# Own memory for the query rows, and the entries of the first two batches written one at a time, in a gated cross-attention and expert kernel

## The chip, the cores and the metric

The kernel runs on one core of one Trainium2 chip. The metric is the device time of one execution in microseconds (us). The kernel before took 585.84 us in the median of three runs (584.13 to 592.4).

## The reference, cut to what matters

Four batches of 512 tokens of width 256 go through gated cross-attention with 16 heads, and then through eight experts of which each token uses two.

```
x = x + tanh(g_xattn) * (softmax(q k^T / 4) v Wo^T + bo)     q from layernorm(x), k and v from ctx
n = layernorm(x);  top2 = top_k(n gate, 2);  w = softmax(top2)
x = x + tanh(g_ffn) * sum over the two experts e of
        w_e * ((silu(n w0_e) * (n w1_e)) wo_e)               w0, w1: 256 x 512, wo: 512 x 256, e < 8
```

## The kernel before, in words

**Attention.** It runs over 4 batches x 16 slots (4 groups of four heads x 4 blocks of 128 keys), 64 slots numbered 0 to 63. In each slot TensorE makes scores (L1133), ScalarE takes two exponentials of 128 x 1024 (L668), and TensorE weighs the values (L1147). In between stand *units*: projections, row maxima (TensorE L1076, VectorE L937), the turning of outputs, the second norm, the router's choice and rank. Each unit has a due time in slots; the sorted list gives one order that TensorE, VectorE and ScalarE all follow. ScalarE and TensorE work strictly in their written order.

**Stacking.** Queries and keys are split in two fp16 parts in `nat`, and SyncE copies them into the stacked arrays `QS` and `KS` by 12 DMAs for each group of heads (`stack`, L368). For the last batch those of the fourth group are due at slot 48.05, and the first maximum of that group, which waits for them, at slot 49.7. `QS` lies in the memory of the last expert's weights, which is why the trace calls it `WE`: "WE<-nat" is a query stack, "KS<-nat" a key stack.

**Expert weights.** There are 24 parts (8 experts x w0, w1, wo), 512 KB each. GpSimd issues the load of part n + 2 after it has done part n (`low_part`, L504). ScalarE makes the high part and a scaled copy (`high_part`, L634: L638 and L640) at the slot `high_slot(n)`, and GpSimd then subtracts to get the low part (L510). Parts 0 to 20 are due at slot 1 + 5n // 2, the last at slot 51. Parts 21 to 23 belong to the expert whose memory holds `QS`: high parts at slots 54, 57 and 60, low parts at slots 56, 58 and 64, in part behind waits for the scores.

**Routing.** When a batch is ranked (unit `rank`, L801 writes the slots), GpSimd writes its entries (token and weight, 8 bytes each) into a DRAM table at their slots, by indirect DMAs of 128 entries (L531), two for each tile of 128 tokens, eight for a batch. Ranks are due at slots 29.4, 45.4 and 55.3 for batches 0, 1 and 2. GpSimd's jobs are sorted by slot, and it runs them one after another; the slot of an entry job is only its place in that order.

**Experts.** After the attention come 39 tiles of 128 rows. SyncE reads the entries of the first 16 tiles from the table once all entries of batches 0 to 2 have landed (L420 and L423); GpSimd gathers the rows (L568) once the attention is done; TensorE turns them (L1178) and multiplies; GpSimd adds the results to the output (L581). Before the first tile TensorE waits for all 24 parts.

```
def low_part(n):
    ...
    pool.wait_ge(s_w16, n + 1)
    nc.gpsimd.tensor_tensor(WE[:, e, 2 * m + 1, :], part_stage(n), WE[:, e, 2 * m, :], ...)
    pool.wait_ge(s_wsplit, n + 1)
    if n + 2 < 3 * NE:
        load_part(n + 2)
```

Of the kernel before, what the change touches and what calls it, by code (L numbers as in the profile page):

```python
# [6 lines left out]
F16 = mybir.dt.float16  # L7
I32 = mybir.dt.int32
U32 = mybir.dt.uint32
# [4 lines left out]
P = 128  # L14
EPS = 1e-5
WSCALE = 16.0
PACE = 5
MSCALE = 256.0


def program(nc, x, ctxT, g_xattn, g_ffn, wq, bq, wk, bk, wv, bv, woT, bo, gate, w0, w1, wo, out):
    TOKENS, D = x.shape
    B, _, S = ctxT.shape
    KD = D // P
    TT = S // P
    TILES = TOKENS // P
    H = 16
# [5 lines left out]
    SLOTS = NG * TT  # L33
    _, NE = gate.shape
# [14 lines left out]
    with ExitStack() as ctx:  # L49
        def sb(name, shape, dt):  # L50
            return ctx.enter_context(nc.sbuf_tensor(name, shape, dt))
# [7 lines left out]

        ident = sb("ident", [P, P], F32)  # L60
        WE = sb("WE", [P, NE, 6, KD * HID], F16)
        last_expert = WE[:, NE - 1, :, :].rearrange("p a n -> p (a n)")
        X = sb("X", [P, TILES, D], F32)
        stage = sb("stage", [P, 4, KD, D], F32)
        w32 = sb("w32", [P, 4, KD, D], F32)
# [11 lines left out]
        turned = sb("turned", [P, KD, S], F32)  # L77
        c32 = sb("c32", [P, KD, S], F32)
        nat = sb("nat", [P, 2, 2, 2, S], F16)
        QS = last_expert[:, 0:4096].rearrange("p (h s) -> p h s", h=H // 2)  # L80
        KS = sb("KS", [P, H // 2, S], F16)
        V = sb("V", [P, 2, TT, H, VW], F32)
        mx = sb("mx", [P, 2, TT, G], F32)
# [12 lines left out]
        entry = sb("entry", [P, TILES, 2, 2], I32)  # L96
# [13 lines left out]
        slot = sb("slot", [P, 2, TILES], I32)  # L110
# [36 lines left out]
        slot_d = nc.dram_tensor("entry_by_slot", (SPARE, 2), I32, kind="Internal").ap()  # L147
# [42 lines left out]
        s_score = sem("scores_done")  # L190
# [18 lines left out]
        s_idput = sem("tokens_placed")  # L209
# [46 lines left out]
        def rank_slot(b):  # L256
            return gate_slot(b) + (1.1 if b >= B - 2 else 1.5)
# [66 lines left out]
        def part_of(n):  # L324

            e, m = divmod(n, 3)
            return e, (0, 2, 1)[m] if e == NE - 1 else m

        LAST_HIGH = (SLOTS * (B - 1) + 6, SLOTS * (B - 1) + 9, SLOTS * (B - 1) + 12)
        LAST_LOW = (SLOTS * (B - 1) + 8, SLOTS * (B - 1) + 10, SLOTS * B)

        def high_slot(n):

            return LAST_HIGH[n - 3 * NE + 3] if n >= 3 * (NE - 1) else 1 + PACE * n // 2

        def low_slot(n):
            return LAST_LOW[n - 3 * NE + 3] if n >= 3 * (NE - 1) else high_slot(n)

        def context_slot(b):
            return SLOTS * (b - 2) + 10.5 if b > 1 else 0
# [9 lines left out]
        def _(sp):  # L352
# [15 lines left out]
            def stack(t, b, g):  # L368
# [8 lines left out]
                for r in range(2):  # L377
                    i = 2 * g + r
                    for o, part in enumerate(((0, 0, 1), (0, 1, 0))[t]):
                        rows = slice(64 * r + DH * o, 64 * r + DH * (o + 1))  # L380
                        to = QS[rows, 2 * g:2 * g + 2, :] if t == 0 else KS[rows, 2 * g:2 * g + 2, :]
                        sp.dma_start(to, nat[DH * i:DH * i + DH, t, part, :, :]).then_inc(s_stack[g], 16)  # L382
# [7 lines left out]
            def maxima(b, g):  # L390

                emptied(sp, "mt", b, g)
                for r in range(2):
                    row = 64 * r + KS_ROWS
                    sp.dma_start(QS[row:row + 1, 2 * g:2 * g + 2, :],
                                 mrow[2 * r:2 * r + 2, g, :]).then_inc(s_mrow[g], 16)
# [64 lines left out]
        def _(pool):  # L461
# [41 lines left out]

            def low_part(n):  # L504
                e, m = part_of(n)
                if n in (3 * NE - 3, 3 * NE - 1):

                    pool.wait_ge(s_score, 2 * SLOTS * (B - 1) + (4 if n == 3 * NE - 3 else 8) * TT)
                pool.wait_ge(s_w16, n + 1)
                nc.gpsimd.tensor_tensor(WE[:, e, 2 * m + 1, :], part_stage(n), WE[:, e, 2 * m, :],  # L510
                                        ALU.subtract).then_inc(s_wsplit, 1)
# [3 lines that stand above are left out]
# [5 lines left out]
            def output_bias(b):  # L520

                pool.wait_ge(s_xn, b + 1)
                if b == 0:
# [2 lines left out]
                nc.gpsimd.tensor_tensor(rows, rows, bo_b[:, :].rearrange("p (a d) -> p a d", a=1).broadcast_to([P, TT, D]),  # L526
                                        ALU.add).then_inc(s_xbo, 1)

            def place_tile(t):
                for k in range(2):  # L530
                    pool.indirect_dma_start(slot_d[:, :], bass.IndirectOffsetOnAxis(slot[:, k, t:t + 1].bitcast(U32), 0),  # L531
                                            entry[:, t, k, :], None).then_inc(s_idput, 16)

            def place_early_tile(t):

                pool.wait_ge(s_slot, t // TT + 1)
                if t == 0:
                    pool.wait_ge(s_zero, 16 * 3)
                place_tile(t)

            pad_keys(0)
            pad_keys(1)
# [9 lines left out]
            jobs = [(low_slot(n), 0, low_part, n) for n in range(3 * NE)]  # L552
            for b in range(B):
                if b:
                    jobs.append((context_slot(b), 1, load_context, b))
                jobs.append((SLOTS * (b - 1) + 3, 2, output_bias, b))
                if b < B - 1:
                    for t in range(TT):
                        jobs.append((rank_slot(b) + (0.3 + 0.01 * t if b == B - 2 else 1 + 1.3 * t), 3, place_early_tile, TT * b + t))
            for _, _, job, arg in sorted(jobs, key=lambda j: j[0:2]):  # L560
                job(arg)

# [151 lines left out]
        def _(dve):  # L714
# [149 lines left out]
            for r in range(2):  # L864
                nc.vector.memset(QS[64 * r + 32:64 * r + 64, :, :], 0.0).then_inc(s_qpad, 1)
            dve.wait_ge(s_x0, 16)
# [158 lines left out]
        def _(pe):  # L1025
# [8 lines left out]
            def unit(u):  # L1034
# [35 lines left out]
                elif kind == "max":  # L1070
                    _, _, g, tt, j = u
                    if (tt, j) == (0, 0):
                        pe.wait_ge(s_stack[g], 16 * 12 * (b + 1))
                    r, pair = j % 2, 2 * g + j // 2
                    head = slice(64 * r, 64 * (r + 1))
                    last = nc.tensor.matmul(dst, QS[head, pair, P * tt:P * (tt + 1)],  # L1076
                                            KS[head, pair, :], start=True, stop=True)
# [202 lines left out]
```

## Time and profile before

| what | value |
|---|---|
| median of the runs | 585.84 us |
| the profiled execution | 585.28 us |
| its span, first to last instruction | 583.5 us |
| TensorE busy | 474.7 us (81%) |
| VectorE busy | 383.1 us (66%) |
| ScalarE busy | 260.2 us (45%) |
| GpSimd busy | 225.6 us (39%) |

The span is shorter than the execution by what lies before the first and after the last instruction. An engine's share is a mean over two stages with different limits: attention up to about 373 us of the span, the expert tiles from 377 us on. Idle time of an engine matters only where others wait for it.

### The profile page before, as it was taken

To read this page: it belongs to the slowest core of one execution; us is meant where nothing else is said; L and a number is where in the kernel's file an instruction comes from. 1 tells how busy PE (TensorE), PEld (TensorE's weight loads), DVE (VectorE), ACT (ScalarE), POOL (GpSimd) and SP (SyncE) were. 2 spreads that over 40 slices of the span, in tenths; PEclk is the share of its full clock that TensorE was granted. 3 is DMA by queue.
4 is the path that set the end of the run, shared out by engine and by line. 5 is a ranking of instruction groups with operands and counts; after the bars stand their busy time and mean duration, and the time that the engine had idled before them with its cause. 6 is when DMAs were issued, how large, how long until landed. Compare 5 with 4: busy or idle time off the path is not lost.

```text
span 583.5 us, 9070 instructions
## 1 busy us (share of the span) xinstructions
PE 474.7 (81%) x2730; PEld 222.4 (38%) x2730; DVE 383.1 (66%) x859; ACT 260.2 (45%) x323; POOL 225.6 (39%) x186
## 2 busy tenths in 40 slices
PE   3678998798888788779838870789799999999992
PEld 1312222122342122243213310256566666666661
DVE  8798887968678668778836650156856556665561
ACT  2205576956566546466544891522312222222220
POOL 7310333342304461211442062413655766555533
PEclk9855999989898799889878896799999999999998
DMA  8423123321405320313151205123245543333332
GB/s 266 115 72 82 38 93 103 101 67 36 136 20 154 84 44 36 101 51 100 55 59 40 70 2 36 29 72 74 38 36 47 74 66 59 62 62 56 55 31 34
DMA packets 33693, 40.23 MB, mean 69 GB/s; under 512 B 12624, under 2 KB 25744, under 8 KB 33648
## 3 DMA queue, kind: packets, MB, share of 16 engines
q0 software_dynamic: 12544, 24.95, 22.1%
q1 hardware_dynamic: 21104, 14.71, 9.9%
q8 instruction: 26, 0.43, 0.4%
q14 instruction: 19, 0.16, 0.1%
HBM read 23.25 MB, written 10.02 MB: 57 GB/s over the span
## 4 chain that ended last, share of the span: by engine, by line
PE 33%; DVE 21%; issue 16%; DMA 16%; POOL 6%; SPq 4%; ACT 2%; POOLq 1%; DVEq 0%; ACTq 0%
DMA out<-E,filled 10%; DVE mx L937 8%; PE PV L1147 7%; PE WB L1061 5%; PE WB L1076 5%; SPq L382 4%; DMA WE<-nat 3%; PE WB L1097 2%; PE SC L1133 2%; POOL E L568 2%; PE WB L1068 2%; DMA stage<-in_w 2%; POOL out L581 2%; DVE nat L922 2%; DVE nat L923 2%
## 5 line engine op out<-in xcount | busy, mean ns | idle before, releaser
L937 DVE TENSOR_REDUCE mx<-WB 128x1 f32<-128x512 f32 x256 | 160.3, 681 | 39.9 <-PE WB L1076 39.3
L668 ACT ACTIVATE E<-SC 128x1024 f32<-128x1024 f32 x128 | 126.2, 1022 | 76.2 <-PE SC L1133 75.4
L510 POOL TENSOR_TENSOR WE<-stage,WE 128x1024 f16<-128x1024 f32 x24 | 51.0, 2126 | 190.9 <-ACT stage L640 174.8
L1076 PE MATMUL WB<-KS,WE 64*128 64x512 f16 x256 | 80.8, 442 | 36.2 <-DVE mx L937 16.9
L581 POOL DMA_INDIRECT out<-E,filled x39 | 61.8, 1584 | 71.4 <-ACT E L699 62.8
L1147 PE MATMUL PV<-E,V 128*17 128x512 f32 x512 | 76.2, 671 | 0.7 <-ACT OT L614 0.4
L1133 PE MATMUL SC<-WE,KS 64*128 64x512 f16 x256 | 58.3, 417 | 17.5 <-ACT E L668 17.2
L1076 PEld LDWEIGHTS WB<-KS,WE 64*128 64x128 f16 x256 | 18.2, 95 | 130.1 <-DVE mx L937 69.5
L1030 PE MATMUL SC<-WE,nat 128*128 x156 | 60.4, 387 | 5.5 <-DVE nat L990 5.1
L692 ACT ACTIVATE E<-SC 128x512 f32<-128x512 f32 x39 | 23.3, 597 | 92.4 <-PE SC L1032 92.4
L1031 PE MATMUL SC<-WE,nat 128*128 x156 | 60.3, 386 | 0.0
L1032 PE MATMUL SC<-WE,nat 128*128 x156 | 60.1, 386 | 0.0
L988 DVE CAST nat<-WB 128x256 f16<-128x256 f32 x39 | 16.5, 424 | 66.2 <-PE WB L1178 66.2
L568 POOL DMA_INDIRECT E<-rows_by_token,filled x39 | 38.7, 992 | 22.4 <-issue 10.4
L531 POOL DMA_INDIRECT entry_by_slot<-entry,slot x32 | 31.3, 977 | 31.1 <-DVE slot L801 21.9
L638 ACT ACTIVATE WE<-stage 128x1024 f16<-128x1024 f32 x24 | 25.3, 1055 | 12.3 <-DMA stage<-in_w 12.3
L627 ACT ACTIVATE turned<-WB 128x512 f32<-128x512 f32 x24 | 14.2, 596 | 33.0 <-PE WB L1091 13.9
L1003 DVE CAST nat<-WB 128x512 f16<-128x512 f32 x39 | 26.5, 680 | 2.7 <-PE WB L1199 2.7
L1133 PEld LDWEIGHTS SC<-WE,KS 64*128 64x128 f16 x256 | 12.7, 96 | 40.1 <-ACT E L668 25.1
L1005 DVE TENSOR_TENSOR nat<-WB,nat 128x512 f16<-128x512 f32 x39 | 26.9, 691 | 1.3
L699 ACT ACTIVATE E<-PV,filled 128x256 f32<-128x256 f32 x24 | 11.4, 474 | 33.9 <-PE PV L1032 31.2
L997 DVE TENSOR_TENSOR E<-SC,E 128x512 f32<-128x512 f32 x39 | 26.5, 679 | 0.0
(147 smaller groups left out, 736.8 us busy)
## 6 DMA issues: line engine op xcount, KB each, us to landing
stage<-in_w POOLq DMA_DIRECT2D x16, 512.0 KB, 4.2
stage<-in_wo POOLq DMA_DIRECT2D x8, 512.0 KB, 4.3
KS<-nat SPq DMA_DIRECT2D x96, 32.0 KB, 2.0
WE<-nat SPq DMA_DIRECT2D x96, 32.0 KB, 2.0
c<-in_ctxT POOLq DMA_DIRECT2D x4, 512.0 KB, 6.0
out<-X SPq DMA_DIRECT2D x4, 512.0 KB, 3.1
rows_by_token<-xn SPq DMA_DIRECT2D x4, 512.0 KB, 3.3
X<-in_x SPq DMA_DIRECT2D x1, 1536.0 KB, 11.3
```

The source lines that it names most:

```text
L510: nc.gpsimd.tensor_tensor(WE[:, e, 2 * m + 1, :], part_stage(n), WE[:, e, 2 * m, :], ALU.subtract).then_inc(s_wsplit, 1)
L531: pool.indirect_dma_start(slot_d[:, :], bass.IndirectOffsetOnAxis(slot[:, k, t:t + 1].bitcast(U32), 0), entry[:, t, k, :], None).then_inc( ...
L568: pool.indirect_dma_start(xg[:, i % NX, :], None, (rows_d[0:KNOWN, :] if i < FIRST else rows_d[:, :]), bass.IndirectOffsetOnAxis(filled[:, ...
L581: pool.indirect_dma_start((out[0:KNOWN, :] if i < FIRST else out[:, :]), bass.IndirectOffsetOnAxis(filled[:, i, 0:1].bitcast(U32), 0), ysb ...
L668: nc.scalar.activation(E[:, n % 4, :, :], SC[:, n % 2, :, :], ACT.Exp, scale=SCORE_SCALE).then_inc(s_exp, 1)
L937: last = nc.vector.reduce_max(mx[:, g % 2, tt, (j % 2) * 2 + j // 2:(j % 2) * 2 + j // 2 + 1], src, AX_X)
L1030: nc.tensor.matmul(dst, sh, mh, start=first, stop=False)
L1031: nc.tensor.matmul(dst, sh, ml, start=False, stop=False)
L1032: return nc.tensor.matmul(dst, sl, mh, start=False, stop=last)
L1076: last = nc.tensor.matmul(dst, QS[head, pair, P * tt:P * (tt + 1)], KS[head, pair, :], start=True, stop=True)
L1133: last = nc.tensor.matmul(SC[:, n % 2, r, :], KS[head, 2 * g + pp, P * st:P * (st + 1)], QS[head, 2 * g + pp, :], start=True, stop=True)
L1147: last = nc.tensor.matmul(PV[32 * j:32 * j + VW, :], V[:, b % 2, st, G * g + j, :], E[:, (2 * s + j // 2) % 4, j % 2, :], start=(st == 0), ...
```

## The change

`QS` gets an array of its own, 8 KB in each partition, and no longer shares the last expert's memory. The special slots and waits of parts 21 to 23 go; all 24 parts follow one rule, high and low at slot 1 + 9n // 4, so that part 20 is due at slot 46, 21 at 48, 22 at 50 and 23 at 52. The order of the last expert's parts becomes w0, w1, wo like the others'. The entries of batches 0 and 1 are no longer placed by tiles (two DMAs together, every 1.3 slots from one slot after the rank) but one DMA at a time, every 1.1 slots from 0.7 slots after the rank: at 30.1 to 37.8 and 46.1 to 53.8. Batch 2's eight stay together at slots 55.6 and on; batch 3's stay where they are.

```
-PACE = 5
+PACE = 9
...
-        QS = last_expert[:, 0:4096].rearrange("p (h s) -> p h s", h=H // 2)
+        QS = sb("QS", [P, H // 2, S], F16)
...
-            return e, (0, 2, 1)[m] if e == NE - 1 else m
-        LAST_HIGH = (SLOTS * (B - 1) + 6, SLOTS * (B - 1) + 9, SLOTS * (B - 1) + 12)
-        LAST_LOW = (SLOTS * (B - 1) + 8, SLOTS * (B - 1) + 10, SLOTS * B)
+            return e, m
         def high_slot(n):
-            return LAST_HIGH[n - 3 * NE + 3] if n >= 3 * (NE - 1) else 1 + PACE * n // 2
+            return 1 + PACE * n // 4
         def low_slot(n):
-            return LAST_LOW[n - 3 * NE + 3] if n >= 3 * (NE - 1) else high_slot(n)
+            return high_slot(n)
...
             def low_part(n):
-                if n in (3 * NE - 3, 3 * NE - 1):
-                    pool.wait_ge(s_score, 2 * SLOTS * (B - 1) + (4 if n == 3 * NE - 3 else 8) * TT)
...
+            def place_choice(t, k):
+                pool.indirect_dma_start(slot_d[:, :], bass.IndirectOffsetOnAxis(slot[:, k, t:t + 1].bitcast(U32), 0),
+                                        entry[:, t, k, :], None).then_inc(s_idput, 16)
             def place_tile(t):
                 for k in range(2):
+                    place_choice(t, k)
-            def place_early_tile(t):
+            def place_early_choice(n):
+                t, k = divmod(n, 2)
                 pool.wait_ge(s_slot, t // TT + 1)
-                if t == 0:
+                if n == 0:
                     pool.wait_ge(s_zero, 16 * 3)
-                place_tile(t)
+                place_choice(t, k)
...
-                    for t in range(TT):
-                        jobs.append((rank_slot(b) + (0.3 + 0.01 * t if b == B - 2 else 1 + 1.3 * t), 3, place_early_tile, TT * b + t))
+                    for n in range(2 * TT):
+                        jobs.append((rank_slot(b) + (0.3 + 0.01 * n if b == B - 2 else 0.7 + 1.1 * n), 3, place_early_choice, 2 * TT * b + n))
```

## Rows read from the trace of the kernel before

**Rows 1.** Busy time by stretch: bounds, us, busy by engine, clock share, DMA share, GB/s.

```profile
core 0: us, PE busy (x) PEld busy (x) DVE busy (x) ACT busy (x) POOL busy (x), PEclk, DMA share, GB/s
297.50:305.50 8.00, 0.00 (x0) 0.00 (x0) 0.00 (x0) 1.05 (x2) 3.90 (x4) 0.61 0.78 75
...
349.40:363.80 14.40, 1.05 (x8) 0.16 (x8) 0.00 (x0) 2.02 (x3) 4.61 (x3) 0.65 0.55 37
...
377.00:583.50 206.50, 189.16 (x1227) 124.85 (x1224) 120.31 (x268) 50.37 (x88) 105.74 (x84) 0.97 0.37 55
```

**Rows 2.** Waits: who waited for whom, us in total, times, longest us.

```profile
PE WB L1076 <- DMA WE<-nat: 8.2, 1, 8.2
...
ACT WE L638 <- DMA stage<-in_w: 12.3, 1, 12.3
...
DVE nat L922 <- DMA WE<-nat: 2.7, 1, 2.7
...
SPq L420 <- DMA entry_by_slot<-entry,slot: 41.9, 2, 25.7
```

**Rows 3.** Timeline of GpSimd: start us, us, engine, line, operation, idle before.

```profile
286.99 1.02 POOL L531 DMA_INDIRECT entry_by_slot<-entry,slot  x1 [0.30 <-issue]
...
296.70 0.75 POOL L500 DMA_DIRECT2D stage<-in_w  x1 [0.30 <-POOL WE L510]
297.76 1.00 POOL L531 DMA_INDIRECT entry_by_slot<-entry,slot  x1 [0.31 <-issue]
...
339.09 0.99 POOL L531 DMA_INDIRECT entry_by_slot<-entry,slot  x1 [19.77 <-DVE slot L801]
...
348.00 0.97 POOL L531 DMA_INDIRECT entry_by_slot<-entry,slot  x1 [0.30 <-issue]
...
351.43 0.75 POOL L500 DMA_DIRECT2D stage<-in_w  x1 [0.30 <-POOL WE L510]
...
373.93 0.99 POOL L568 DMA_INDIRECT E<-rows_by_token,filled  x1 [1.40 <-PE PV L1147]
```

**Rows 4.** Timeline of SyncE's DMA queue, same columns.

```profile
293.86 3.75 SPq L382 DMA_DIRECT2D WE<-nat  x6
...
360.59 17.32 SPq L423 DMA_DIRECT2D filled<-entry_by_slot  x16
```

**Rows 5.** DMA issues: xcount, KB each, median us from issue to landing; last two single loads.

```profile
stage<-in_w POOLq DMA_DIRECT2D x16, 512.0 KB, 4.2
WE<-nat SPq DMA_DIRECT2D x96, 32.0 KB, 2.0
filled<-entry_by_slot SPq DMA_DIRECT2D x39, 1.0 KB, 1.8
...
stage<-in_w POOLq DMA_DIRECT2D x1, 512.0 KB, 8.5
...
stage<-in_w POOLq DMA_DIRECT2D x1, 512.0 KB, 10.3
```

**Rows 6.** Chain that ended last: start us, us, what.

```profile
98.10 0.98 PE PV L1147 x8
100.79 0.98 PE PV L1147 x8
...
104.03 0.98 PE PV L1147 x8
...
204.35 8.30 DMA WE<-nat
...
297.02 8.40 DMA WE<-nat
```

**Rows 7.** Timeline of TensorE, columns as in rows 3.

```profile
290.44 1.05 PE L1147 MATMUL PV<-E,V 128*17 128x512 f32 x8
...
307.14 1.91 PE L1147 MATMUL PV<-E,V 128*17 128x512 f32 x8
...
377.07 0.38 PE L1178 MATMUL WB<-ident,E 128*128 128x128 f32 x2
```

More of the change, by code:

```diff
@@ L61, in program @@
         WE = sb("WE", [P, NE, 6, KD * HID], F16)
-        last_expert = WE[:, NE - 1, :, :].rearrange("p a n -> p (a n)")
         X = sb("X", [P, TILES, D], F32)
@@ L527, in output_bias @@
                                         ALU.add).then_inc(s_xbo, 1)
+            def place_choice(t, k):
+                pool.indirect_dma_start(slot_d[:, :], bass.IndirectOffsetOnAxis(slot[:, k, t:t + 1].bitcast(U32), 0),
+                                        entry[:, t, k, :], None).then_inc(s_idput, 16)
             def place_tile(t):
                 for k in range(2):
-                    pool.indirect_dma_start(slot_d[:, :], bass.IndirectOffsetOnAxis(slot[:, k, t:t + 1].bitcast(U32), 0),
-                                            entry[:, t, k, :], None).then_inc(s_idput, 16)
-            def place_early_tile(t):
+                    place_choice(t, k)
+            def place_early_choice(n):
+                t, k = divmod(n, 2)
                 pool.wait_ge(s_slot, t // TT + 1)
-                if t == 0:
+                if n == 0:
                     pool.wait_ge(s_zero, 16 * 3)
-                place_tile(t)
+                place_choice(t, k)
             pad_keys(0)
```

## Prediction

> **What bounds the kernel now.** I read the page first. Its forty slices show TensorE at eight or nine tenths nearly everywhere; two slices stand out, one near 300 us at three tenths and one near 357 us at none. The busy table by stretch sizes these two holes [rows 1]: for 8.0 us from 297.5 us TensorE and VectorE do nothing, and for 14.4 us from 349.4 us TensorE does 1.05 us of work and ScalarE 2.02 us. The table of waits names what ended them [rows 2]. The first is TensorE's maximum of the last group of heads, waiting 8.2 us for the last query stack. The second is ScalarE waiting 12.3 us for an expert weight; with ScalarE stopped, the exponentials behind it stop, and TensorE and VectorE with them. After 377 us TensorE is busy for 189.16 of 206.5 us [rows 1], and nothing of the change lies there. So the question is by how much the first tile, turned at 377.07 us [rows 7], starts earlier.
>
> GpSimd's timeline says why the weight was late [rows 3]. Its load, part 23, was issued at 351.43 us, behind eight entry DMAs that began at 339.09 us, which had themselves waited 19.77 us for batch 2's slots. And it took 10.3 us to land where the median load takes 4.2 [rows 5]. The other slow load, 8.5 us, is the one issued at 296.70 us, with four entry DMAs from 286.99 us in front and four from 297.76 us behind [rows 3, 5]. So entry DMAs cost GpSimd only 1 us each, but seem to hold the DMA engines for far longer: the eight of batch 2 were issued in 10 us, yet SyncE, which waits for all of them, issued its first read of the table at 360.59 us [rows 4], 21.5 us after the first, some 2.7 us each.
>
> **The second hole.** After the change part 23 is loaded after part 21 (slot 48) and used at slot 52, before batch 2's rank. GpSimd's wait for batch 2's slots has only entries behind it, no load. The 12.3 us go, and so does part 23's ScalarE work there (two operations, 2.02 us in [rows 1]): the attention's end moves by 14.4 us. Why not all of it counts comes below.
>
> **The first hole.** SyncE issued the last six query stacks from 293.86 us on, the last of them at 297.02 us, and that one landed 8.40 us later [rows 4, 6] where the median is 2.0 [rows 5]. In its way were the pending entries and the slow load. After the change GpSimd's order around it is: low part 20, load 22, two entries; low part 21 at slot 48, load 23, two entries; then the same after parts 22 and 23 with no load. Part 21 takes the place in time of the one before that led to the load at 296.70 us. So when the last stack is issued, two entries are pending that were issued some 8 us earlier, in place of four, and the next two are issued just after it. Bounds: nothing gained, if those still hold it 8.2 us; 8.2 us gained, if nothing waits. I take 6.0: a normal landing of 2.0 us leaves about 2 of the 8.2. A hole also costs clock for a while after it: the granted share is 0.61 in it [rows 1], and the weighing that took 1.05 us before it took 1.91 us after [rows 7]. With the scores, maxima and turns beside that weighing I take 1.5 us for this (0 to 2.5).
>
> A like late landing stands in batch 2: a stack issued at 204.35 us landed 8.30 us later [rows 6], and VectorE waited 2.7 us for it [rows 2]. After the change the pair of entries that fell on it comes at other slots (after parts 13 and 14, due at slots 30 and 32). Gain between 0 and 2.7 us; I take 1.3.
>
> What this weighs is how an entry delays a stack that has no byte in DRAM. The row shows that it did: 8.30 us in place of 2.0 [rows 5, 6]. The Trainium skill, page "DMA: Bandwidth & Descriptors", section "Queues, rings and completion order", has a rule for it: a DMA's semaphore increment is a strongly ordered write that lands only after every earlier write of that DMA engine, across its queues. By it a stack is late by whatever entries are still unwritten ahead of it on its engines, however well they are spread, which speaks for the first rival below; what it would give is worked out there, from rows.
>
> **What is added.** By slot 55 ScalarE and GpSimd do all 24 parts where they did 22. Each costs ScalarE about 2.0 us ahead of the next exponentials. In the stretch around 100 us a slot without a part took 2.69 us and the next, with one, 3.24 us [rows 6], so 0.55 us each seen; bounds 0 and 2.0 us. I take 1.0 us, hence 2.0 us for two. A load's lead falls from five slots to four and a half; at 2.69 us for a short slot that is 12 us, which still holds the two operations of 2.02 us together, a subtraction of about that length and the slow load of 8.5 us to within 1 us, so I take nothing. Queries in their own memory cost no instruction. Sixteen entry DMAs stay sixteen; their waits for the rank find it done, as now.
>
> **The sum.** Two paths lead to the first turned tile.
> - Attention's path: 14.4 us, plus 6.0 + 1.5 + 1.3 - 2.0 = 6.8 us before that, so about 21 us; with part 22's work also moved from the last slots, up to 2 more.
> - The table's path: batch 2's slots, eight entries, first read of the table, gather. The change shortens none of these four. From 339.09 us the read is at 360.59 us, lands 1.8 us later [rows 4, 5], and the gather takes 3.1 us to the turn, as from 373.93 to 377.07 us [rows 3, 7]: 365.5 us. Now it has 11.5 us to spare. It moves only with the rank, that is by the 6.8 us. So it gives a start at 365.5 - 6.8 = 358.7 us.
>
> Attention's path would be ready at about 356 us or sooner, so the table ends last: the gain is 377.07 - 358.7 = 18.3 us. From the profiled execution, 585.28 us, that leaves **567.0 us**. The median of the runs shown is 0.56 us above it, which changes nothing. The second hole is thus replaced, in small part, by TensorE waiting for the first gather.
>
> **Rivals.**
> 1. *The first hole stays.* The margin is thin: SyncE's last stack was issued at 297.02 us, the second batch of entries began at 297.76 us [rows 3, 6]. If SyncE is a microsecond or two later, two fresh entries go ahead of it and it lands 8.3 us late, as at 204.35 us. Then 6.0 and 1.5 fall away, the rank moves by -0.7 us, and the gain is 11.5 - 0.7 = 10.8 us: 574.5 us. For it: the two late landings both stood beside pending entries. Against: two in front in place of four.
> 2. *The table is not the bound.* If the eight entries land faster without a load among them (part 23's ran from 351.43 us to its landing at 361.8), attention ends last: gain 22 to 24 us, about 562 us. Against: the load began 12 us into their 21.5.
> 3. *Slower.* Place: the stacks of the last two batches, slots 30 to 54, where entries now stand after every part. Price: if all four stacks of the last batch landed at 8.3 us in place of 2.0 and each was waited for, 4 x 6.3 = 25 us on the rank. It decides from 11.5 us of added delay on, since the table's path then turns its first tile later than 377.07 us: 585.3 + 25 - 11.5 = about 599 us. Against: entries stood beside stacks of batch 2 as well, and the table of waits holds only one long wait of TensorE for a stack [rows 2].
> 4. *It doesn't do what it says*: a load still behind an entry that waits for its rank, at slot 46.1 behind rank 45.4. If load 23 is late by as much as now, the attention ends only 7 us earlier: 578 us. Against: today's entries of batch 1 waited 0.30 us for issue alone [rows 3].
>
> **How the numbers follow.** Forecast 0.61, rival 1 0.20, rival 2 0.09, rival 3 0.05, rival 4 0.05. About 2% (11.7 us) can be told from no change, so faster means below 574.1 us. Forecast and rival 2 are all there but for 0.03; of rival 1 some 0.07; rival 4 none: faster 0.74. Rival 3 is slower: 0.05. Within 2%: 0.21. The range for 8 in 10 runs from 561 us (first hole gone whole, clock and batch 2's landing at their best, or rival 2) to 576 us (rival 1 with the added parts at 2 us each).
>
> **What would show it.** No ScalarE wait for a weight load after 340 us; all loads issued before batch 2's entries; TensorE's wait for the last stack at about 2 us; SyncE's first table read still about 21.5 us behind batch 2's first entry, and the first tile turned about 5 us behind that read, with TensorE idle for a few microseconds before it; the stretch from the first turn to the end still near 206.5 us. A tile turned as soon as the attention ends would make the table's path wrong; a stack wait near 8 us, the first hole; a stretch after the turn that differs by more than 3 us, the claim that nothing moves there.

## The result, and the profile after

The changed kernel took 579.64 us in the median of four runs (575.69 to 587.94), the kernel before on the same chip 588.35 us: a ratio of 0.989, interval 0.984 to 0.9935. In a second series of runs the same kernel gave 0.988, interval 0.982 to 0.9945 (572.16 to 581.26 us). Ratios and intervals leave out runs in a slower state, 1.5% and more above the fastest of their kernel, so they differ a little from the quotient of the medians. So the change gains 1.1%, where 3.1% was forecast, and the median lies above the forecast's range of 561 to 576 us. The profiled execution took 575.69 us with a span of 573.9 us, 8.7 us more than the 567.0 us forecast; that difference is what the rest of this text explains. The other 4 us of the median's miss lie between executions: the kernel before, too, had a median of 588.35 us here, 3.1 us above the execution from which the forecast started.

The waits of the changed kernel (who waited for whom, us in total, times, longest us), over the whole span:

```profile
POOL entry_by_slot L521 <- DVE slot L796: 12.6, 1, 12.6
PE WB L1071 <- DMA QS<-nat: 8.1, 3, 4.1
```

The line of the kernel before for the same stretch (the 8.2 us in [rows 2] are those after 260 us alone):

```profile
PE WB L1076 <- DMA WE<-nat: 9.8, 3, 8.2
```

ScalarE's wait for a weight load is gone, and with it the second hole. TensorE's wait for the last query stack fell from 8.2 to 2.9 us, but its waits for stacks fell only from 9.8 to 8.1 us together, as a new one of 4.1 us stands near 106 us. Busy time by stretch, the first two as in [rows 1], the third from the first turned tile on:

```profile
297.50:305.50 8.00, 4.75 (x22) 1.62 (x22) 1.50 (x3) 4.50 (x6) 3.15 (x4) 0.69 0.30 82
349.40:363.80 14.40, 7.35 (x56) 2.38 (x48) 1.37 (x4) 8.07 (x10) 1.37 (x2) 0.94 0.02 0
...
365.40:573.90 208.50, 190.68 (x1224) 125.34 (x1224) 120.55 (x268) 48.51 (x86) 106.16 (x84) 0.96 0.37 55
```

GpSimd's timeline, as [rows 3]:

```profile
298.18 0.81 POOL L494 DMA_DIRECT2D stage<-in_wo  x1 [0.30 <-POOL WE L501]
299.30 0.98 POOL L521 DMA_INDIRECT entry_by_slot<-entry,slot  x1 [0.30 <-issue]
...
339.88 0.97 POOL L521 DMA_INDIRECT entry_by_slot<-entry,slot  x1 [12.63 <-DVE slot L796]
...
348.81 0.97 POOL L521 DMA_INDIRECT entry_by_slot<-entry,slot  x1 [0.30 <-issue]
...
362.52 0.99 POOL L563 DMA_INDIRECT E<-rows_by_token,filled  x1 [12.74 <-DMA filled<-entry_by_slot]
```

Batch 2's first entry is issued at 339.88 us. It was 339.09 us before, and was to be 332.3 us. From there the chain that ended last (start us, us, what) goes as forecast, through the table to the gather:

```profile
298.37 3.19 DMA QS<-nat
...
348.81 10.15 DMA entry_by_slot<-entry,slot
...
359.98 1.72 DMA filled<-entry_by_slot
...
362.52 2.78 DMA E<-rows_by_token,filled
```

TensorE's timeline shows the first tile's turn behind the gather, with 5.09 us of idle time in front, and after it products that take 0.63 us each, where they take 0.38 us later on:

```profile
365.44 0.66 PE L1173 MATMUL WB<-ident,E 128*128 128x128 f32 x2 [5.09 <-DMA E<-rows_by_token,filled]
...
367.56 0.63 PE L1026 MATMUL SC<-WE,nat 128*128 x1
...
377.26 0.38 PE L1026 MATMUL SC<-WE,nat 128*128 x1
```

TensorE's granted clock over the first tile was 0.51; 0.50 is the lower of its two levels (1.2 GHz), 1.00 the upper (2.4 GHz). It was below 1.00 in the kernel before as well. The changed kernel, then the kernel before:

```profile
365.40:372.40 7.00, 5.89 (x16) 2.38 (x17) 0.85 (x2) 0.00 (x0) 2.56 (x3) 0.51 0.36 76
```

```profile
377.00:382.60 5.60, 4.54 (x19) 2.06 (x17) 0.85 (x2) 1.89 (x3) 2.36 (x3) 0.70 0.34 90
```

### The profile page after: what moved, and what is told of

Its sections match the earlier page's. It is cut to its first block, busy times and chain, and to the rows that moved or that the text cites. A ratio compares the mean times of both kernels' runs of the same rounds, so it can differ in the third digit from the quotient of the medians.

```text
span 573.9 us, 9069 instructions
## 1 busy us (share of the span) xinstructions
PE 473.8 (83%) x2730; PEld 222.5 (39%) x2730; DVE 385.9 (67%) x859; ACT 260.6 (45%) x323; POOL 226.1 (39%) x186
## 4 chain that ended last, share of the span: by engine, by line
PE 44%; DVE 22%; issue 12%; DMA 12%; POOL 3%; SPq 2%; ACT 2%; POOLq 1%; ACTq 0%; DVEq 0%
DVE mx L932 9%; PE PV L1142 8%; DMA out<-E,filled 6%; PE WB L1056 6%; PE WB L1071 5%; PE WB L1092 3%; PE SC L1025 3%; PE SC L1027 3%; PE SC L1026 3%; PE SC L1128 2%; SPq L376 2%; PE WB L1063 2%; DMA QS<-nat 2%; DMA entry_by_slot<-entry,slot 2%; DVE xn L751 2%
## 5 line engine op out<-in xcount | busy, mean ns | idle before, releaser
L1071 PE MATMUL WB<-KS,QS 64*128 64x512 f16 x256 | 79.8, 436 | 32.9 <-DVE mx L932 16.1
L1071 PEld LDWEIGHTS WB<-KS,QS 64*128 64x128 f16 x256 | 18.0, 95 | 126.8 <-DVE mx L932 70.3
L1128 PE MATMUL SC<-QS,KS 64*128 64x512 f16 x256 | 56.3, 406 | 1.9 <-ACT E L663 1.7
L1025 PE MATMUL PV<-WE,nat 128*128 x96 | 26.2, 273 | 0.2 <-issue 0.2
L1026 PE MATMUL PV<-WE,nat 128*128 x96 | 26.2, 273 | 0.0
```

The costliest lines, as they stand in the source:

```text
L1025: nc.tensor.matmul(dst, sh, mh, start=first, stop=False)
L1026: nc.tensor.matmul(dst, sh, ml, start=False, stop=False)
L1128: last = nc.tensor.matmul(SC[:, n % 2, r, :], KS[head, 2 * g + pp, P * st:P * (st + 1)], QS[head, 2 * g + pp, :], start=True, stop=True)
```

## The experiments

The end of the second exponential of a slot, read from ScalarE's timeline, is the ruler below: "slot 31 is 6.3 us later" compares two kernels there. The points that decide the time, in each profiled execution (us):

| kernel | batch 2's first entry | first read of the table | first tile turned | from there to the end |
|---|---|---|---|---|
| before | 339.09 | 360.59 | 377.07 | 206.5 |
| changed | 339.88 | 359.98 | 365.44 | 208.5 |
| again | 336.84 | 356.51 | 362.04 | 208.3 |
| entries_only | 330.44 | 349.83 | 366.75 | 208.1 |
| weights_only | 350.33 | 368.96 | 374.47 | 207.2 |
| late23 | 337.48 | 356.13 | 361.60 | 207.2 |
| clear | 354.53 | 374.35 | 379.90 | 208.2 |
| clear_late | 351.61 | 371.10 | 376.54 | 208.3 |
| clear2 | 341.61 | 360.15 | 365.62 | 207.1 |
| clear2_late | 336.97 | 355.83 | 361.28 | 207.4 |
| load_late | 335.52 | 355.03 | 360.50 | 207.5 |
| twice | 339.88 | 370.02 | 375.54 | 208.8 |
| wo_first | 347.53 | 365.88 | 374.89 | 206.5 |
| ctx_first | 341.46 | 362.11 | 367.59 | 208.1 |
| ctx_load_late | 333.96 | 355.04 | 360.50 | 208.5 |
| ctx_norm | 330.86 | 351.86 | 357.39 | 208.4 |

**The change in two halves.** First the kernel before with its early entries one at a time, and nothing else:

```
-  rank_slot(b) + (... else 1 + 1.3 * t), 3, place_early_tile, TT * b + t
+  rank_slot(b) + (... else 0.7 + 1.1 * n), 3, place_early_choice, 2 * TT * b + n
```

> The kernel before with one part of the change alone: the entries of batches 0 and 1 one at a time; query rows still in the last expert's memory, weights at the old slots. Theory: TensorE's wait for the last query stack falls from 8.2 to about 3 us as in the changed kernel, since two entries in place of four are pending ahead of it; ScalarE's wait of 12 us for part 23 stays, since its load still stands behind batch 2's entries. The rank comes about 4.6 us earlier, and so does the end: ratio to before 0.990 to 0.994. Rival: the long wait came from the load beside the stack, not from the entries; then it stays near 8 us and the ratio is 1.00.

It took 576.04 us, ratio 0.990 [0.986, 0.993]. Batch 2's first entry comes 8.7 us earlier than before, more than the 6.8 us that the forecast gave the whole change; TensorE waits 4.1 us for the last stack, and the late weight load stays (ScalarE waits 10.5 us). In time this half alone gains as much as the whole change (0.990 against 0.989). Some 3 us of the 8.7 lie ahead of slot 28, where the two kernels still do the same, and are scatter. Then the changed kernel with the entries by tiles, as they were:

> The changed kernel with the entries placed by tiles as before: own query memory and the new weight slots alone. Theory: ScalarE never waits for a weight load after 340 us, but TensorE's wait for the last query stack is back at about 8 us, since four entries are pending when it is issued; the rank is later than before by 3 to 5 us (two more parts and part 23 ahead of the norm), the first tile is turned at 368 to 371 us, 6 to 9 us earlier than before: ratio 0.986 to 0.992. Rival: with the other order of loads the stack's wait is 3 us even with entries by tiles; then it equals the changed kernel, 0.984.

583.70 us, ratio 1.004 [0.999, 1.008]: no gain, where 0.986 to 0.992 was expected. TensorE waits 6.2 us for the last stack, and batch 2's first entry comes 11.2 us later than before. So the half that was forecast at 2.0 us, the denser pace of the parts, costs 9.4 us with the new entries (339.88 - 330.44, of which that scatter may be 3) and 11.2 us with the old (350.33 - 339.09), and eats what the entries give.

**The same kernel again.**

> The changed kernel itself, to see how far it scatters on the chip on which the next kernels run. If the collision of batch 0's second pair of entries with the last stack of batch 2 falls one way in some executions and the other way in others, its times spread over 8 us or more (575 to 584 us) and a profiled execution shows the first tile's turn near 365 us or near 373 us. If the collision is not what scatters, the times lie within 3 us of each other.

576.48 us (572.16 to 581.26), a spread of 9 us. The profiled execution ran the same instructions 3.0 us faster to batch 2's slots. GpSimd and TensorE around the last stack, in this execution:

```profile
299.70 0.81 POOL L494 DMA_DIRECT2D stage<-in_wo  x1 [0.30 <-POOL WE L501]
```

```profile
301.32 0.39 PE L1071 MATMUL WB<-KS,QS 64*128 64x512 f16 x2 [0.99 <-DMA QS<-nat]
...
302.23 1.05 PE L1142 MATMUL PV<-E,V 128*17 128x512 f32 x8
```

and TensorE in the first:

```profile
301.70 0.61 PE L1071 MATMUL WB<-KS,QS 64*128 64x512 f16 x2 [2.89 <-DMA QS<-nat]
...
303.28 1.91 PE L1142 MATMUL PV<-E,V 128*17 128x512 f32 x8
```

Here SyncE issued the last stack at 299.22 us, half a microsecond ahead of part 23's load, and it landed in 1.96 us; there the load, at 298.18 us, was 0.2 us ahead of the stack, which took 3.19 us. There TensorE waits 2.89 us, here 0.99 us; there it then runs at a granted clock of 0.50 from 302 to 306 us, here at 1.00, and the weighing takes 1.91 us there and 1.05 us here. At the end of slot 50 this execution was 1.5 us behind the other, at the end of slot 51 it is 2.9 us ahead: 4.4 us between two executions in which the load and the stack went out in opposite order, less than a microsecond apart. Not all of it is the order alone: as TensorE came to the stack later here, it would have waited less in any case. The collision that the expectation named is another one; it falls the same way in both these executions, so it is not shown to scatter.

**Part 23 in front of batch 2's norm.**

```
-            return 1 + PACE * n // 4
+            return {23: 57}.get(n, 1 + PACE * n // 4)
```

> The changed kernel, but the last weight part (23) is made at slot 57 in place of 52, behind batch 2's rank. Theory: its two ScalarE operations (2.1 us) stood right in front of the square root of batch 2's second norm, at slot 52, and so on the way to batch 2's rank; the rank comes 2 to 3 us earlier (slots written at 336.5 to 337.5 us in place of 339.4), batch 2's first entry too, and as the table's path ends last, the first tile is turned at 362.5 to 363.5 us in place of 365.4 and the whole is 2 to 3 us shorter than the changed kernel. Rival: the rank is late because TensorE ran at the low clock between 317 and 331 us and not because of part 23; then the rank moves by less than 1 us. Rival: the attention ends last; then part 23's 2.1 us just move behind the rank and nothing is gained.

570.81 us, ratio 0.981 [0.975, 0.988], an interval that overlaps that of the changed kernel, so the evidence is in the trace: slot 54 ends 3.0 us earlier than in the changed kernel, measured from slot 52, batch 2's first entry comes 2.4 us earlier, as expected, and the first tile is turned 3.8 us earlier. The last 1.4 us lie between entry and turn, where the kernels differ by up to 2.5 us anyway. ScalarE in the changed kernel, and then in this one:

```profile
320.38 1.05 ACT L633 ACTIVATE WE<-stage 128x1024 f16<-128x1024 f32 x1
321.45 1.06 ACT L635 ACTIVATE stage<-stage 128x1024 f32<-128x1024 f32 x1
322.53 1.28 ACT L613 ACT_TABLE_LOAD   x1
```

```profile
320.38 0.60 ACT L609 ACTIVATE OT<-PV 128x512 f32<-128x512 f32 x1 [3.28 <-PE PV L1142]
320.99 1.28 ACT L613 ACT_TABLE_LOAD   x1
```

The two operations of part 23, 2.1 us, stand right before the square root of batch 2's norm, for which VectorE then waits 2.38 us (0.57 us in the kernel before, 0.35 us here), and batch 2's rank stands behind that norm. VectorE in the changed kernel:

```profile
324.06 0.18 DVE L731 RECIPROCAL rstd<-sd 128x4 f32<-128x4 f32 x1 [2.38 <-ACT sd L613]
```

**Entries clear of the stacks.** Entries of batches 0 and 1 in bunches, where I took no stack to be under way:

```
-  rank_slot(b) + (0.3 + 0.01 * n if b == B - 2 else 0.7 + 1.1 * n)
+  rank_slot(b) + 0.3 + 0.01 * n if b == B - 2 else
+      (50.1 if b else 37.1 if n < 6 else 41.1) + 0.01 * n
```

> The changed kernel with the entries of the first two batches issued in GpSimd's program only where no stack is under way: six of batch 0 after part 16 and two after part 18, all eight of batch 1 after part 22. Theory (pending entries hold the stacks back): the last stack of the last batch lands about 2 us after its issue, TensorE's longest wait for a stack falls from 4.1 to 2 us or less and the clock after it is higher, batch 2's slots come 3 to 6 us earlier than in the changed kernel's profile (339.9 us), and the loss of up to 9 us at slots 32 to 35 is gone: 568 to 572 us, and a narrower spread. Rival (the stacks are late because of the weight loads and context loads, not the entries): the stacks land as late as before and the time stays near 577 us. Second rival: batch 1's entries are now issued so late that they are still being written when batch 2's begin, and the first read of the table comes more than 21.5 us after batch 2's first entry; then nothing is gained.

> The kernel before this one (entries clear of the stacks) with part 23's arithmetic at slot 57, behind batch 2's rank. If the two losses (stacks behind entries, part 23 in front of batch 2's norm) are separate, they add: batch 2's first entry near 334 us, first tile turned near 358 us, 564 to 568 us. That would be the forecast's 567 us, by the forecast's path. If part 23 costs nothing there once the first hole is smaller, it is as the kernel before this one.

590.51 us, ratio 1.010 [1.006, 1.013], and 585.31 us, ratio 0.999 [0.995, 1.002]. I had miscounted: a part's subtraction runs about a slot behind its due time, and batch 0's six entries went out at 236.14 us and after, in the middle of the stacks. The chain, and the waits, of the first of the two:

```profile
242.96 11.75 DMA QS<-nat
...
273.90 7.50 DMA QS<-nat
```

```profile
PE WB L1071 <- DMA QS<-nat: 20.5, 5, 7.8
```

Stacks behind six and two entries land 11.75 and 7.50 us after their issue, and 16 us are lost by slot 46; the stacks of the third group, with no entry pending, take 1.9 to 2.0 us each. The weight loads issued ahead of those two stacks had landed by then (at 239.6 and 273.1 us), so of what went out ahead of them the entries are left as the cause. Moved one part earlier (34.1, 39.1 and 50.1):

> As the kernel of the clear entries, one part earlier for batch 0, whose six entries went out in the middle of a stack there: six entries of batch 0 behind part 15's subtraction, two behind part 17's, batch 1's eight behind part 22's. Theory (a stack is late by the entries pending when it is issued, and by nothing else here): every stack of the last two batches lands within 2 to 4 us of its issue, TensorE's wait for stacks in all is below 3 us where the changed kernel has 8.1, batch 2's slots come 3 to 6 us earlier than at 339.9 us, the time is 568 to 573 us, and it scatters less than the changed kernel's 572 to 581 us. Rival (the gain of spread entries lies in their spread, and sixteen in two bunches block the transfers behind them for 20 us): as slow as the first try, 580 us or more.

> The same with part 23's arithmetic at slot 57. If part 23's 2.1 us in front of batch 2's norm and the late stacks are separate losses, they add: batch 2's first entry at 331 to 335 us, the first tile's turn some 24 us behind it, 563 to 569 us, which is where the forecast had put the changed kernel. If the same few microseconds were counted twice, it is as the kernel before it.

574.20 us, ratio 0.990 [0.985, 0.994], and 570.82 us, ratio 0.985 [0.979, 0.991]. The times lie within 4.2 and 6.8 us. The theory that entries alone delay stacks is refuted by the first: TensorE's waits for stacks sum to 9.6 us, where less than 3 us was expected, and batch 2's slots come 1.7 us later than in the changed kernel. In the second TensorE waits 3.8 us at the last stack, which landed in 3.67 us behind part 23's load alone:

```profile
303.46 0.61 PE L1071 MATMUL WB<-KS,QS 64*128 64x512 f16 x2 [3.80 <-DMA QS<-nat]
```

The same load issued 9 us later, behind part 22's subtraction:

```
-                if n + 2 < 3 * NE:
-                    load_part(n + 2)
+                for m in {21: [], 22: [23]}.get(n, [n + 2] if n + 2 < 3 * NE else []):
+                    load_part(m)
```

> As the kernel before (clear entries, part 23's arithmetic at slot 57), and part 23's load, which that kernel issues between the last two stacks of the last batch, issued behind part 22's subtraction instead, some 10 us later. In that kernel the last query stack landed 3.7 us after its issue and TensorE waited 3.8 us for it, at half clock for the 6 us after. Theory (the rest of the first hole is this one load in front of the last stack, and the wait is paid for a second time in clock): the stack lands 2.0 us after its issue, TensorE waits 2.2 us or less for it, the granted clock of the next 6 us stays above 0.8, batch 2's first entry comes 3 to 5 us earlier, near 333 us, and the time is 564 to 567 us. Rival (TensorE is early there by itself, so the wait of some 4 us stays whatever lands): within 1 us of the kernel before.

570.60 us, ratio 0.9825 [0.977, 0.988]: no difference in time that these runs can tell. The stack lands in 1.97 us and TensorE waits 2.02 us:

```profile
301.03 0.61 PE L1071 MATMUL WB<-KS,QS 64*128 64x512 f16 x2 [2.02 <-DMA QS<-nat]
```

The clock is 0.50 from 302 to 304 us in place of 302 to 308, and slot 51 ends 3.1 us earlier (0.65 us of it were there at slot 50), but only 1.5 us of it reach batch 2's entries, and 0.8 us the turn. So the load causes 1.8 of the 3.8 us, the other 2.0 us of the wait stay without it, and both are worth less than I expected.

**The table's path.** Batch 2's eight entries also to an unused second table, ahead of the real ones, all sixteen waited for:

```
+                if b == B - 2:
+                    for n in range(2 * TT):
+                        jobs.append((rank_slot(b) + 0.2 + 0.01 * n, 3, place_copy, 2 * TT * b + n))
```

> The changed kernel, with batch 2's eight entries written also to a second, unused table in front of the real ones, so that sixteen entry DMAs stand between batch 2's slots and the table's first read. Theory (the entries' writing bounds the start): the first read of the table comes 40 us after the first entry in place of 20, and the first tile's turn and the end move by about 20 us, to 595 us. Rival (the first read waits for something else, or the writes of two DMAs run side by side): the move is 10 us or less, which is what GpSimd needs to issue eight more.

586.84 us in a single run. GpSimd, then the chain:

```profile
339.88 0.97 POOL L522 DMA_INDIRECT entry_copy<-entry,slot  x1 [12.79 <-DVE slot L804]
...
358.94 0.97 POOL L522 DMA_INDIRECT entry_by_slot<-entry,slot  x1 [0.30 <-issue]
```

```profile
358.94 10.07 DMA entry_by_slot<-entry,slot
370.02 1.73 DMA filled<-entry_by_slot
```

The first read comes 10.0 us later and the turn 10.1 us later than in the changed kernel, and the span is 10.4 us longer. So this path does set the start of the tiles, microsecond for microsecond. But the move is the rival's: eight more entries cost the 10.2 us that GpSimd needs to issue them (1.27 us each), and the last still lands some 10 us after its issue. The writes overlap; they are not 2.7 us each in sequence, as the forecast read them.

**Something for TensorE to do while it waits.** Two projections of the last batch in front of the first tile's turn:

```
-        after_tile = {-1: order[LATE:LATE + 3], 0: order[LATE + 3:LATE + 5], ...
+        after_tile = {-1: order[LATE:LATE + 5], ...
```

> The changed kernel, but the two output projections of batch 3 (4 x 2 us of TensorE work in two units) stand before the first tile's turn in place of behind the first tile's products. Theory: TensorE idles from about 360 to 365.4 us waiting for the table's path, so the two units cost nothing there and 4 us fewer afterwards, and the first tile no longer runs at half clock: its products took 7.0 us from the turn to the first silu in the changed kernel and 5.5 us before. Gain 4 to 5.5 us against the changed kernel. Rival: VectorE's and SyncE's work behind these units (sums, norm statistics, the store) delays the first tile's split; then the gain is under 2 us.

579.07 us, ratio 0.987 [0.982, 0.992]: no gain on the changed kernel that can be told. In the trace the two, the first at half clock (3.44 us), with a wait between them, outlast the gap, and the first turn follows them, 6.5 us behind the issue of the first gather in place of 2.9. In that trace the attention ends 7.6 us later than in the changed kernel's, and its time is 583.2 us, so it does not show why the other runs, down to 570.81 us, give no clear gain.

**Where the parts' pace loses.** All kernels above with the new pace show a wait of TensorE for a stack of 3.8 to 4.3 us near 106 us that the kernel before does not have. GpSimd and the chain of the changed kernel there:

```profile
100.02 0.72 POOL L494 DMA_DIRECT2D stage<-in_w  x1 [0.30 <-POOL WE L501]
100.74 0.72 POOL L509 DMA_DIRECT2D c<-in_ctxT  x1
```

```profile
101.24 5.01 DMA QS<-nat
```

The load of batch 2's context is due at slot 10.5. Before, the parts around it were due at slots 8 and 11, and it went out at 94.20 us, ahead of the query stacks. Now a part is due at slot 10: the load stands behind that part's wait for ScalarE, and goes out together with a weight load, half a microsecond ahead of the last stack. Its due time moved, alone:

```
-            return SLOTS * (b - 2) + 10.5 if b > 1 else 0
+            return SLOTS * (b - 2) + 9.9 if b > 1 else 0
```

> The changed kernel with one due time moved: the context loads of batches 2 and 3 at slots 9.9 and 25.9 in place of 10.5 and 26.5, so that GpSimd issues the first in front of part 4's subtraction, as the kernel before did, and not behind it. In the changed kernel it is issued at 100.74 us, 0.7 us behind a weight load and half a microsecond ahead of the last query stack, which lands 5.0 us after its issue; TensorE waits 4.1 us, and the exponentials of slots 15 to 24 end 4 us later than in the kernel before. Theory (the new pace of the parts pushed the context load into the stacks; that, and not ScalarE's arithmetic, is most of what the denser pace costs): the wait of 4.1 us falls to 1 us or less, slots 15 to 24 end 3 to 5 us earlier than in the changed kernel, and as much is left at batch 2's slots unless later collisions change: 570 to 575 us. Rival (ScalarE's two operations for each part are the cost): the wait goes, but slots 15 to 24 gain 1 us at most and the time stays at 577.

576.32 us, ratio 0.9845 [0.979, 0.990]. The wait falls to 2.3 us and slots 13 to 32 end 1.7 us earlier, between theory and rival: the weight load stays in front of the stack, which takes 3.14 us. And the 1.7 us are lost again at slots 33 and 34, where a stack lands only 7.33 us after its issue, beside batch 0's first entries and a weight load; batch 2's first entry is 1.6 us later than in the changed kernel. On top of load_late:

> The version with clear entries, part 23's arithmetic at slot 57 and its load behind part 22, and the context loads as in the kernel before this one. If the losses are separate, batch 2's first entry moves from 335.5 us to 331 to 333 us (the forecast's value was 332.3), the first tile is turned some 25 us behind it, and the time is 564 to 568 us. If the 4 us are given back at a later wait, for example at the stacks of batch 2, it stays at 570.

570.23 us, ratio 0.974 [0.969, 0.978]. The gain is 1.6 us at batch 2's entries, not 3 to 4, and the table then takes as much longer: the turn is at 360.50 us in both. Last, part 11 at slot 26 in place of 25 (before the change no part was due at slot 25; the nearest were due at 23 and 26):

```
-            return {23: 57}.get(n, 1 + PACE * n // 4)
+            return {11: 26, 23: 57}.get(n, 1 + PACE * n // 4)
```

> As ctx_load_late, with part 11 at slot 26 in place of 25, so that GpSimd's subtraction of it does not run beside VectorE's second norm of batch 0. In the changed kernel the four operations of that norm took 3.19 us beside the subtraction, where they took 1.38 us without, and slots 27 and 28 lost 2.9 us against the kernel before. Theory (the two engines slow each other there): the four take 1.4 us, and slots 27 to 33 gain 1.5 to 3 us over ctx_load_late: 562 to 567 us. Rival (VectorE's order has slack there): no change against ctx_load_late.

567.33 us (564.81 to 571.52), ratio 0.969 [0.964, 0.975]: the best version, and faster than the changed kernel, whose two intervals begin at 0.982 and 0.984. Against ctx_load_late the intervals overlap, so for this last step the trace decides. VectorE's four operations of batch 0's second norm, with GpSimd's subtraction, in the changed kernel:

```profile
170.98 3.19 DVE L751 TENSOR_SCALAR xn<-X,mv,rstd 128x256 f32<-128x256 f32 x4
```

```profile
171.20 2.18 POOL L501 TENSOR_TENSOR WE<-stage,WE 128x1024 f16<-128x1024 f32 x1 [10.50 <-ACT stage L635]
```

and in this one, where the subtraction runs at 176.15 us:

```profile
169.98 1.45 DVE L751 TENSOR_SCALAR xn<-X,mv,rstd 128x256 f32<-128x256 f32 x4
```

Slots 28 to 32 end 2.4 to 4.4 us earlier than in ctx_load_late, and batch 2's first entry comes 3.1 us earlier. Of that the norm's 1.7 us are seen directly. The edit also moves part 11's two ScalarE operations (2.1 us) from before the norm's end to behind it, and what these give is not separated.

## Why the prediction was wrong, step by step

**The second hole: right.** No wait for a weight load is left after 340 us. Slot 60 ends 0.6 us earlier than in the kernel before and slot 63 16.9 us, so the hole itself gave 16.2 us (14.4 us and up to 2 more were forecast). The whole attention, with the 6.8 us in front, was to end 21 to 23 us earlier; it ends 16.9 us earlier.

**The table as the next bound: right, and the sum stands or falls with it.** The first tile follows batch 2's first entry by 24.0 to 26.5 us in all kernels of the table in which the attention is done by then, but for the one with sixteen entries (35.7) and the one with projections ahead of the turn (27.4); the forecast took 26.4 us. TensorE idles 5.1 us in front of it, as foreseen. Only the reason given for the length was wrong: the entries overlap, and are not written at 2.7 us each (the experiment with sixteen).

**"It moves only with the rank, that is by the 6.8 us": this is the step that failed.** Batch 2's first entry came 0.8 us later, not 6.8 us earlier. Slot by slot, changed kernel against the kernel before:

| step | forecast | profile |
|---|---|---|
| added parts, batch 2's stacks (slot 50) | +0.7 (2.0 - 1.3) | +1.5 |
| the last stack and the clock behind it (slot 51) | -7.5 | -4.6 |
| part 23 in front of batch 2's norm (slot 53) | in the 2.0 above | +3.0 |
| slots 54 and 55 | 0 | +0.9 |
| sum | -6.8 | +0.8 |

- *The added parts* were priced as ScalarE's time, at 1.0 us each. Their cost is where they put other things. Slot 31 ends 6.3 us later than before: some 4 us were lost by slot 15, at a query stack behind the context load, which the new pace moved past a part's wait, and nearly 3 us at slot 27, at batch 0's norm beside a subtraction. The first is shown in part (ctx_first: the context load is 1.7 us of it; the weight load beside it was not taken away), the second for the norm's 1.7 us (ctx_norm). Of the 6.3 us the changed kernel gets 4.9 back at slots 32 to 35, around the late stack of the kernel before; with the old entries (weights_only) it gets nothing back and is 7.8 us late there. So the +1.5 us of the table is a loss and a gain that nearly cancel: that it stands near the forecast's +0.7 is luck. The prediction asked what the new order does to weight loads and entries, and not what it does to the context load.
- *The last stack* was to land in about 2.0 us; it took 3.19, as part 23's load had gone out 0.2 us ahead of it. The two entries that the forecast counted as pending had landed at 294.8 and 297.6 us, before the stack went out at 298.37 us. The prediction has that load in its order and gives it no price. Where the stack took 2.0 us, slot 51 alone was 4.4 us shorter (again, which came to the stack 1.5 us later) and 2.5 us shorter (load_late against clear2_late).
- *Part 23* had been costed by its duration and not by what stands behind it. In the kernel before, no part was due between slots 51 and 54, where batch 2's norm is. late23 shows the price: 3.0 us by slot 54, 2.4 us at batch 2's first entry.

**The stretch after the turn: 2.0 us too long.** It is 208.5 us in place of 206.5. From the turn to the end of the first tile's twelve products TensorE took 7.0 us in place of 5.5, which is 1.5 of the 2.0 us: all twelve ran at the lower clock, where in the kernel before about half of them did. What the other 0.5 us are is not shown. The other versions sort by this clock (wo_first, with other work in front of the turn, left out): the nine whose granted clock was 0.50 for all of the first 6 us behind the turn have 208.1 to 208.8 us, the five with 0.58 to 0.72 have 207.1 to 207.5. The gap in front sorts them less well. Gaps of 4.6 us and more all have the low clock throughout, and those of 2.2 to 4.2 us only in part, but clear_late has it after 2.7 us, and entries_only without any wait for the gather. The forecast had this gap, and did not price the clock behind it, although it did for the first hole.

**The sum, mended.** 358.7 us, plus 7.6 us at batch 2's entries, less 0.9 us from there to the turn, is the 365.4 us of the profile; plus 208.5 us and the same 1.8 us outside the span, 575.7 us. With most of those losses taken out again, and the entries moved as well (ctx_norm), batch 2's first entry comes at 330.86 us, as early as with the entries alone (330.44), the turn at 357.39 us, and the time is 567.33 us: the forecast's path was there, and the change as it was made did not reach it. That this is the forecast's 567.0 us to within half a microsecond is luck, as it is another kernel and its stretch after the turn is 208.4 us. What stays open is how much of the spread between runs of the changed kernel comes from the order at the last stack; one pair of executions differs by 3 us at batch 2's first entry.

**The rivals.** The first, "the first hole stays", gave 574.5 us and lies nearest to the profiled execution's 575.69 us, but by luck: it had the last stack land in 8.3 us behind fresh entries, and the stack landed in 3.19 us behind a load, while the rest was lost at the parts. The fourth, 578 us, lies nearest to the median, and its mechanism did not occur, as no load was late. The third, entries that delay stacks, showed its force in the clear experiment, but in the changed kernel the new order of the entries helped (by 8.7 us with the old parts, of which 3 us may be scatter, and 10.5 us with the new). The rule of the Trainium skill weighed there (page "DMA: Bandwidth & Descriptors", section "Queues, rings and completion order"), by which a stack waits for earlier writes of its DMA engines, agrees with the stacks of 11.75 and 7.50 us behind entries and of 1.9 to 2.0 us without. By it loads count as entries do, which the forecast did not use; the stacks of 3.0 to 4.2 us behind a load agree, but no run here separates this order from a load and a stack sharing the same DMA engines.

## What to carry to other kernels

When work is spread over a strict order, price each piece by what it is put in front of on every engine and queue (a square root that a norm waits for, a load that must leave before the stacks), not by its own duration. Transfers that others wait for need a clear stretch of a few microseconds ahead of them, and a due time is not an issue time: read from the trace when a queue really got there. And where the forecast leaves TensorE a new idle gap, add a price for the products behind it at the lower clock.

## What the runs showed of the hardware

- Eight-byte entries scattered to DRAM, 128 in a DMA, overlap: DMAs issued every 1.27 us, the last of eight or of sixteen lands some 10 us after its issue.
- A stack of 32 KB issued up to 1.3 us behind one 512 KB load landed in 3.0 to 4.2 us in place of 2.0 (3.02 us in ctx_first, 4.18 us in entries_only), behind a weight load and a context load in 5.0 us.
- After a gap of 2.9 us at the last stack TensorE's granted clock was 0.50 from 302 to 306 us; after 0.99 us in another execution of the same kernel, 1.00.
- VectorE's norm took 3.19 us for four operations while GpSimd subtracted for 2.18 us, and 1.45 us without. The Trainium skill has this (page "SBUF — State Buffer", section "SBUF: two separate sides"): the two share a port pair, and where a VectorE operation is of a kind that needs it (the page names which), whichever of the two starts first holds the pair for its whole instruction. The rows agree: of the four operations one took 2.21 us and ended 0.15 us after the subtraction did; the other three took 0.40 to 0.41 us.
